# Value products of two units in one burst, in the stacked attentions of an eight-block model

**Profile.** How to read it: one execution, slowest core, us unless ns; L and a number is a source line. 1 busy time by engine, 2 the same in 40 slices (tenths; PEclk the granted TensorE clock), 3 DMA queues, 4 the chain that set the end, 5 groups by cost and what they waited for, 6 DMA issues and landing times. The chain is left out here.

```text
span 5985.9 us, 79139 instructions
## 1 busy us (share of the span) xinstructions
PE 5010.7 (84%) x22359; PEld 2507.9 (42%) x22446; DVE 4148.6 (69%) x6070; ACT 3100.1 (52%) x5312; POOL 3286.9 (55%) x2371
## 2 busy tenths in 40 slices
PE   5888888888887888988887999855996899963997
PEld 1333333333332433434343555433664444431664
DVE  5999999999996563056665888643775566642775
ACT  5666666666664454244555777621332577821332
POOL 3888898888885352024443444345333556536333
PEclk8999999999999899998988999966998899976998
DMA  2234322222221002000003333112553433311555
GB/s 80 91 135 159 110 89 89 80 93 88 89 82 39 0 0 86 0 0 0 6 5 82 89 85 90 35 49 71 188 186 107 104 95 98 74 39 51 172 187 176
DMA packets 203028, 494.17 MB, mean 83 GB/s; under 512 B 32432, under 2 KB 57520, under 8 KB 191280
## 3 DMA queue, kind: packets, MB, share of 16 engines
q1 hardware_dynamic: 183536, 451.33, 24.2%
q0 software_dynamic: 18176, 37.79, 1.8%
q10 hardware_dynamic: 960, 0.79, 0.1%
HBM read 381.65 MB, written 108.12 MB: 82 GB/s over the span
## 5 line engine op out<-in xcount | busy, mean ns | idle before, releaser
L396 POOL TENSOR_TENSOR mamba_bu<-mamba_du,mamba_b_all 128x1024 f32<-128x1024 f32 x512 | 1198.4, 2357 | 185.1 <-PE psum L490 169.5
L667 DVE TENSOR_TENSOR_SCAN mamba_bu<-psum,mamba_bu 128x512 f32<-128x512 f32 x1024 | 1189.3, 1205 | 68.9 <-ACT psum L599 34.4
L490 PE MATMUL psum<-mamba_bu,consts 128*128 128x512 f32 x2048 | 965.9, 595 | 8.2 <-issue 5.1
L599 ACT ACTIVATE psum<-mamba_delta,A 128x510 f32<-128x510 f32 x1024 | 682.9, 683 | 387.0 <-DVE mamba_bu L667 373.9
L1647 POOL DMA_INDIRECT results<-ffn_moe_y_rows,ffn_moe_row_of x312 | 302.0, 968 | 506.5 <-DVE ffn_moe_y_rows L1837 425.6
L1762 ACT ACTIVATE ffn_moe_act<-ffn_moe_act 128x512 f32<-128x512 f32 x344 | 216.9, 631 | 687.9 <-DVE ffn_moe_act L1806 494.9
L673 DVE TENSOR_TENSOR mamba_bu<-mamba_bu,psum 128x1024 f32<-128x1024 f32 x448 | 536.5, 1198 | 4.8 <-remote 1.8
L490 PEld LDWEIGHTS psum<-mamba_bu,consts 128*128 128x128 f32 x2048 | 392.8, 192 | 346.1 <-issue 327.9
L2202 POOL TENSOR_TENSOR loc_q_bd<-loc_q_max,weights_l1a 128x512 fp32r<-128x512 f32 x256 | 274.8, 1102 | 378.7 <-DVE loc_q_max L2457 370.2
L2202 POOL TENSOR_TENSOR cau_q_bd<-cau_q_max,weights_l1b 128x512 fp32r<-128x512 f32 x256 | 258.2, 1041 | 243.3 <-DVE cau_q_max L2457 177.6
L2448 DVE TENSOR_REDUCE cau_top<-psum 128x2 f32<-128x512 f32 (+1 forms) x384 | 263.1, 692 | 182.5 <-PE psum L2272 168.8
(11 more groups left out here) (412 smaller groups left out, 11066.0 us busy)
## 6 DMA issues: line engine op xcount, KB each, us to landing
mamba_b_all<-b_rows SPq DMA_DIRECT2D x256, 512.0 KB
ffn_moe_w_gu<-gate_up_parts SPq DMA_DIRECT2D x78, 1024.0 KB
pairs<-empty_rows SPq DMA_DIRECT2D x6, 3432.0 KB, 13.2
ffn_moe_got<-pairs SPq DMA_DIRECT2D x78, 264.0 KB, 3.3
ffn_moe_w_down<-in_l_moe SPq DMA_DIRECT2D x78, 256.0 KB
mamba_c_rows<-b_rows SPq DMA_DIRECT2D x32, 512.0 KB
qk_rows<-loc_qk SPq DMA_DIRECT2D x16, 1024.0 KB, 9.3
ffn_moe_back<-results SPq DMA_DIRECT2D x32, 512.0 KB, 4.9
```

The source lines that it names most:

```text
L396: nc.gpsimd.tensor_tensor(bu[:, J % BU, :, :], du[:, q % 2, :, :], b, ALU.mult).then_inc(bu_ready, 1)
L490: last = nc.tensor.matmul(ysum[:, h, :], mem.ident, bu[:, J % BU, h, :], start=False, stop=(n == NST - 1), skip_group_check=True)
L599: nc.scalar.activation(by_seq(dA[i % DECAYS])[:, :, 1:S], by_seq(delta[:, q % 2, h, :])[:, :, 1:S], ACT.Exp, scale=mem.A[:, q % 2, h * NST ...
L667: nc.vector.tensor_tensor_scan(bu[:, J % BU, h, :], dA[i % DECAYS], bu[:, J % BU, h, :], 0.0, ALU.mult, ALU.add).then_inc(scanned, 1)
```

**Starting point.**

| | before |
|---|---|
| time, median of 3 | 5961.49 us (5955.9 to 5962.55) |
| profiled execution, its own time | 5988.13 us |
| its span | 5985.9 us |
| TensorE busy | 5010.7 us (84%) |
| VectorE busy | 4148.6 us (69%) |
| GpSimd busy | 3286.9 us (55%) |
| ScalarE busy | 3100.1 us (52%) |

**Computes.**

```python
def _local_attention(q, k, v):                     # local: window of 128, blocks of 128 queries
    ...
    allowed = (dist > 0) & (dist <= w) & (k_gpos[:, None, :] >= 0)
    scores = jnp.einsum('bhnqd,bhnkd->bhnqk', qb, kb) * scale
    scores = jnp.where(allowed, scores, NEG)
    attn = jax.nn.softmax(scores, axis=-1)
    ...
    out = jnp.einsum('bhnqk,bhnkd->bhnqd', attn, vb)

# causal, after rotary embedding of Q and K
scores = jnp.einsum('bhqd,bhkd->bhqk', Q, K) / jnp.sqrt(jnp.float32(D_K))
scores = jnp.where(causal[None, None], scores, -jnp.inf)
attn = jax.nn.softmax(scores, axis=-1)
out = jnp.einsum('bhqk,bhkd->bhqd', attn, V)
return out.transpose(0, 2, 1, 3).reshape(b, s, d) @ Wo.T
```

**Patch.**

`weigh` runs for two units after every second turned unit, in place of one after each. TensorE's order in a stage goes from S T W S T W to S T S T W W (S scores, T turned scores, W value products). So that the exponentials needn't wait for the later value products, powers lie in six buffers instead of four. The products and their operands stay.

```diff
@@ -1994,7 +1994,7 @@
-        PT = 4
+        PT = 6
         VR = 3
         qk = sb("qk", 2, 2, T, dt=F32R)
         turned = sb("rope", 2, 2, T) if rope else None
@@ -2335,8 +2335,9 @@
                             pending.append((s - T_LAG, k))
                         if k == 0 and 1 <= s <= STEPS_A:
                             turn_max(s - 1)
-                        while len(pending) > (2 if s < STEPS_A + T_LAG else 0):
-                            weigh(*pending.pop(0))
+                        if len(pending) > 3 or s >= STEPS_A + T_LAG:
+                            for _ in range(2 if s < STEPS_A + T_LAG else len(pending)):
+                                weigh(*pending.pop(0))
                     if part == 2 and 0 <= s - O_LAG < STEPS_A:
                         turn_sums(s - O_LAG)
                     for use in work_uses(s, part):
```

**After the run.** The kernel needs nearly the same time, 0.29% less.

The changed kernel takes 5941.41 us (median of 8, 5938.67 to 5950.76) where the kernel before, beside it, takes 5962.69 us. The ratio is 0.9971, 95% interval 0.9962 to 0.9980: 0.29% or 21 us faster, a quarter of the 85 us forecast and outside the range.

A forecast was written before the change was run, and what follows sets the result against it. TensorE was taken to set the pace in both attention stages. 384 pairs at 0.31 us gave 119 us at most; 30% off for ScalarE left 85 us, so 5876 us, between 5845 and 5925.

The forecast's parts named there:

- The cost of changing shape: TensorE, both attention stages: emptying the array around 32-column value products costs 0.31 us, saved once per pair, 119 us at most.
- Any time cut from TensorE's round should therefore come off the end, until ScalarE is met.: Both attention stages: TensorE, busy 146 and 141 of 150 us, sets the pace, so its savings shorten the kernel.
- ScalarE's take-back: Two seeded units in a row cost ScalarE 2.4 us against TensorE's about 2 us per pair; 30% taken off, leaving 85 us.
- way to no gain: A pair's second turned product waits for exponential and seeding; a third of pairs take 2.9 us, not 2.3: 5965 us.

**Why the prediction was wrong.**

The forecast was 85 us faster, the measured change is 21 us (ratio 0.9971, 0.9962 to 0.9980): right in sign, four times too large. A step below is a block of 128 queries of one sequence; a unit is one group of four heads with one block of 128 keys, so a short step has four units, a long one eight. In each unit TensorE makes a mask with scores, from which VectorE takes the maxima, and the turned scores of an earlier step, of which ScalarE takes the exponentials; the value product multiplies these by the values. A round runs from one unit's scores to the next one's. Seeding is ScalarE's writing of a mask into a bank for a later turned product.

**The cost of changing shape was right in kind, a third too large.** The prediction took 0.31 us off per pair of value products, because one product cost 0.47 us between full-array products and its eight loads only 0.16. In rounds where nothing else waits, a pair saves 0.23 us (two rounds of the long causal step took 2.67 us, then 2.44). The second product of a burst costs about 0.21 us, not 0.16 (0.90 us from turned product to mask with two, 0.69 with one), and with none between it is 0.24, not 0.22: the length of eight loads leaves out the gap up to the next ones. 384 pairs make 88 us, not 119. The Trainium skill, page "TensorEngine Tiling (Array Packing)", section "Tiling Modes", says that changing the tiling mode drains TensorE. The trace agrees in kind, with 0.33 us from a turned product to the value products where a product of the same shape follows after 0.24; the page gives no price, and the sums here do without it.

**The step that failed was the first: "Any time cut from TensorE's round should therefore come off the end, until ScalarE is met."** It was read from busy shares, 146 of 150 us. After the change TensorE was busy 136 of 150 us in the causal stage, and the stage had become only 3 us shorter of 551. A busy TensorE was not a TensorE that sets the pace. The Trainium skill, page "Perfetto Trace Analysis", section "Identifying the Most-Contended Engine", says that matmul busy share is not a good measure of how close a kernel is to roofline, since pipelined instructions look smaller in the trace. This trace agrees that the share misleads, but here in the other direction: 146 of 150 us looked full, and 10 of them went without the stage becoming that much shorter.

**The main cause: in the first round of every step the pace is VectorE's, not TensorE's.** The scores of the second unit need a bank that the first unit's maximum must free, as the turned maximum of the step before takes the other one. In all 29 short causal steps counted the second unit's mask starts 0.06 us after that maximum ends, before the change as after it. In a short causal step the interval from the first unit's scores to the second's was 1.41 us with a value product in it and 1.41 us after the change took it out; when one was put back there, it was 1.41 us again. So that value product had been free. Moving it into a burst saved nothing in the first round and cost 0.22 us in the second. Over both stages the first rounds of the steps lose about 43 us of the 88 in this way (0.45 and 0.38 us a sequence in the causal stage, 0.23 and 0.30 in the local one, 32 sequences each).

**Further waits stand in series.** In the third round of a short step 0.34 and 0.25 us a sequence are lost, 19 us in all, to two waits. Here TensorE turns the sums, and in the local stage and every second causal sequence these come at the end of ScalarE's queue of exponential, seeding and copy: in one such causal step 2.24 us from the second unit's turned product to the turned sums before, 2.23 after. In the other causal sequences a projection lies in the short step, and the round ends on VectorE, whose rotary product must read the projection before TensorE can use its bank again; there the round is 2.21 us before and 2.19 after. The fourth round of a long step loses another 8 us; in the causal stage the turned product there now waits for ScalarE's seeding in every second sequence, and what ends the round in the local stage was not followed up. That makes 70 of 88, and 18 are left over, near the 22 that the two stages gained. With one value product after each of a step's first two units, and pairs in the rest, the kernel took 0.9967 of the time before (0.9953 to 0.9981), no different from pairs throughout (0.9971): of the 0.23 us that the second round of a short step gained, the third took back 0.12 in the causal stage, and 0.21 of 0.22 in the local one.

**ScalarE's take-back was put in the wrong place.** The prediction took 30% off because two seeded units in a row cost ScalarE 2.4 us against a pair of about 2 us (30% of 119 us would leave 83, not 85; nothing hangs on it). Halving the exponentials took 163 us of ScalarE's work away and only 10 to 15 us of time. Not its throughput costs here but single chains in a sequence. The prediction's way to no gain, a second turned product that waits for exponential and seeding, is there, but in one round of twelve and every second causal sequence, and not in a third of the pairs.

**What shows that the saving is there but covered.** With the maxima, exponentials and sums cut to an eighth or a quarter in both kernels, the same change was worth 48 us (5897.8 to 5849.6) in place of 21, and the first short round, 1.41 us in both full kernels, went from 1.25 to 0.94 us. A halved first maximum alone gained 14 us on the kernel before (7 to 18) and 23 us on the changed one by the whole times, and 19 us on each by the lengths of the two stages. So the wait for that maximum had been on the path before the change.

**Open.** Of the 88 us, 40 do not show even with the waits shortened. In part these are the same waits: in the kernel with everything shortened the third round of the short steps still loses 0.20 and 0.22 us a sequence, 13 us, and the first maximum still ends the first round of every short causal step. Another 13 us are lost in the first round of the long steps. There the first turned product of the causal stage comes a mean of 0.77 us after its scores, where it is 0.59 with the same shortening before the change and 0.31 at the shortest, and in 16 of 29 steps it follows within 0.15 us on GpSimd's work on its operand. That points to GpSimd, but no run took this wait away. Neither the six buffers alone nor a third bank of scores was tried.

**What to carry to other kernels.**

Before crediting a saving on the busiest engine, list its rounds by position in the loop and ask of each which semaphore ends it: here three of the twelve rounds of a sequence, the first of each step and the third of the short one, ended on VectorE or ScalarE, and these held 62 of the 88 us. Work that lies inside a wait is free; moved out of it, it must be paid for where it lands. Where several waits follow one another, taking away one may show little, so shorten all of them at once, in both kernels, to see what the change is worth by itself.

**What the runs showed of the hardware.**

Value products of 32 output columns in one burst follow each other more closely than they follow a full product: sixteen loads took 0.38 us where eight took 0.16, and the way from turned product to mask was 0.24 us with none between, 0.69 us with eight loads and 0.90 us with sixteen.
